# A graph attention layer and a masked attention: a new order of loads at the start, and new orders of work on every engine

## The edit

The loads of the start are issued in another order: before, x of graph 0, weights part 0, x of graph 1, weights parts 1 and 2, x of graphs 2 and 3, adjacency, constants, x of graphs 4 to 7. Now x of graph 0, weights part 0, x of graph 1, x of graphs 2 and 3, weights parts 1 and 2, constants, adjacency, x of graphs 4 to 7. The dense products of ones move: 9 in front of the first spread become 8, the 2 in front of the second features part of graph 0 go, and 5 and 1 come in front of the first features part of graphs 0 and 1. The places of all steps on all four engines and all PSUM banks are new; the steps themselves are as they were.

```diff
 PROGRAM = {
     "tensor": [
-        ("spread_a", (0, 1, 5, 7)),
-        ("features0", (2, 4, 10, 12, 18, 19, 20, 22)),
-        ("features1", (3, 6, 8, 9, 11, 46, 78, 83)),
-        ("features2", (13, 14, 16, 23, 25, 26, 43, 44)),
-        ("scores1", (15, 17, 21, 30, 34, 35, 49, 71)),
+        ("spread_a", (0, 1, 2, 3)),
+        ("features0", (4, 5, 6, 7, 21, 42, 43, 45)),
+        ("features1", (8, 9, 10, 11, 14, 17, 55, 58)),
+        ("features2", (12, 13, 18, 19, 20, 24, 28, 29)),
+        ("scores1", (15, 16, 23, 35, 38, 39, 40, 64)),
...
     "vector": [
-        ("x_lo", (0, 4, 7, 8, 10, 12, 13, 15)),
+        ("x_lo", (0, 3, 5, 6, 11, 12, 13, 18)),
         ("split_a", (1,)),
-        ("fold_heads", (2, 5, 9, 11)),
-        ("w_low0", (3,)),
-        ("masks", (6,)),
-        ("max1", (14, 17, 21, 27, 28, 30, 41, 55)),
-        ("fold_out", (16, 18, 20, 22)),
+        ("fold_heads", (2, 7, 8, 9)),
+        ("w_low0", (4,)),
+        ("masks", (10,)),
+        ("max1", (14, 16, 22, 29, 32, 33, 40, 49)),
+        ("fold_out", (15, 19, 21, 23)),
...
 FILL = {
-    ("spread_a", 0): 9,
-    ("features1", 0): 2,
+    ("spread_a", 0): 8,
+    ("features0", 0): 5,
+    ("features0", 1): 1,
 }
...
+            def load_chunk(c, part):
+                sp.dma_start(w_in[:, :, chunk[c]], part).then_inc(s_win[c], 16)
+
             load_x(0)
-            for c, part in enumerate((w_chunk0, w_chunk1, w_chunk2)):
-                sp.dma_start(w_in[:, :, chunk[c]], part).then_inc(s_win[c], 16)
-                if c == 0:
-                    load_x(1)
+            load_chunk(0, w_chunk0)
+            load_x(1)
             load_x(2)
+            load_chunk(1, w_chunk1)
+            load_chunk(2, w_chunk2)
+            sp.dma_start(const[:, :], consts).then_inc(s_const_in, 16)
             sp.dma_start(adj_i[:, :], adj).then_inc(s_adj, 16)
-            sp.dma_start(const[:, :], consts).then_inc(s_const_in, 16)
             load_x(3)
```

More of the change, by code:

```diff
@@ L11 @@
     "tensor": [
-        ("spread_a", (0, 1, 5, 7)),
[7 rows of a table removed]
-        ("features_out_a", (32, 47, 51, 64, 67, 89, 102, 118)),
-        ("features_out_b", (33, 48, 52, 65, 68, 91, 103, 119)),
[3 rows of a table removed]
[L25 to L30, removed]
[6 rows of a table removed]
@@ L37 @@
-        ("out_projection", (138, 145, 161, 167, 175, 185, 190, 191)),
+        ("spread_a", (0, 1, 2, 3)),
[7 rows of a table added]
+        ("features_out_a", (31, 47, 48, 68, 82, 86, 99, 100)),
+        ("features_out_b", (34, 51, 52, 71, 84, 93, 103, 105)),
[3 rows of a table added]
+        ("transpose_gat", (50, 69, 72, 87, 102, 106, 117, 120)),
+        ("ffn_up", (74, 92, 110, 124)),
+        ("ffn_down", (77, 78, 95, 97, 118, 119, 132, 133)),
+        ("transpose_x1", (90, 108, 121, 122, 134, 136, 152, 153)),
+        ("keys", (112, 126, 143, 160)),
@@ L38 @@
+        ("queries", (115, 130, 145, 159)),
[6 rows of a table added]
+        ("out_projection", (142, 151, 168, 169, 178, 184, 190, 191)),
     ],
     "scalar": [
-        ("x_hi", (0, 2, 6, 7, 11, 18, 19, 22)),
-        ("w_heads_hi", (1, 3, 5)),
[10 rows of a table removed]
-        ("attn_hi", (41, 42, 43)),
-        ("wo_out", (45, 66, 71, 93, 95, 120, 132, 147)),
[3 rows of a table removed]
[L57 to L60, removed]
@@ L61 @@
-        ("k_out", (134, 155, 168, 182)),
-        ("q_out", (137, 160, 174, 185)),
[3 rows of a table removed]
-        ("rb_out", (148, 161, 170, 178, 186, 190, 196, 201)),
-        ("p3t_out0", (156, 158, 171, 177, 183, 193, 198, 200)),
+        ("x_hi", (0, 2, 4, 5, 12, 16, 18, 24)),
+        ("w_heads_hi", (1, 7, 9)),
[6 rows of a table added]
+        ("attn_hi", (32, 42, 44)),
[4 rows of a table added]
+        ("wo_out", (49, 70, 72, 97, 113, 124, 131, 133)),
[3 rows of a table added]
+        ("exp_gat", (63, 83, 87, 112, 126, 132, 143, 146)),
+        ("gt_out", (76, 96, 99, 115, 130, 134, 147, 148)),
@@ L68 @@
+        ("hidden_out", (102, 123, 140, 153)),
+        ("x1t_hi_out", (121, 136, 149, 150, 161, 162, 177, 178)),
+        ("k_out", (142, 156, 168, 183)),
+        ("q_out", (145, 159, 171, 181)),
[4 rows of a table added]
+        ("rb_out", (163, 164, 175, 184, 185, 192, 196, 201)),
     ],
     "vector": [
-        ("x_lo", (0, 4, 7, 8, 10, 12, 13, 15)),
+        ("x_lo", (0, 3, 5, 6, 11, 12, 13, 18)),
         ("split_a", (1,)),
-        ("fold_heads", (2, 5, 9, 11)),
-        ("w_low0", (3,)),
-        ("masks", (6,)),
@@ L75 @@
-        ("max1", (14, 17, 21, 27, 28, 30, 41, 55)),
-        ("fold_out", (16, 18, 20, 22)),
[6 rows of a table removed]
-        ("late_masks", (38,)),
[11 rows of a table removed]
-        ("v_out", (112, 150, 181, 182, 211, 213, 220, 230)),
[4 rows of a table removed]
-        ("at_norm", (149, 157, 194, 198, 217, 231, 237, 240)),
[4 rows of a table removed]
-        ("final_norm", (158, 195, 205, 219, 229, 242, 250, 251)),
+        ("fold_heads", (2, 7, 8, 9)),
[3 more added lines that the diff above has]
+        ("fold_out", (15, 19, 21, 23)),
[6 rows of a table added]
@@ L106 @@
+        ("late_masks", (38,)),
[13 rows of a table added]
+        ("v_out", (132, 147, 191, 192, 198, 220, 221, 227)),
+        ("recip3", (137, 149, 168, 186, 199, 211, 222, 234)),
+        ("p3t_out1", (146, 162, 183, 189, 204, 216, 231, 236)),
+        ("at_norm", (159, 181, 200, 203, 217, 229, 238, 240)),
[4 rows of a table added]
+        ("final_norm", (176, 193, 218, 219, 232, 241, 250, 251)),
     ],
@@ L109 @@
         ("w_low2", (1,)),
-        ("x_beta", (2, 8, 11, 14, 17, 24, 31, 38)),
-        ("gat_b2", (3, 7, 9, 12, 18, 26, 32, 37)),
+        ("gat_b2", (2, 7, 9, 16, 22, 25, 28, 29)),
+        ("x_beta", (3, 8, 10, 15, 21, 24, 27, 30)),
         ("attn_lo", (4, 5, 6)),
[4 rows of a table removed]
[4 rows of a table added]
     ],
@@ L120 @@
 BANKS = {
[11 rows of a table removed]
-    "gat": (7, 3, 3, 2, 0, 7, 3, 5),
[13 rows of a table removed]
-    "hid": (5, 2, 3, 6),
-    "k": (1, 6, 6, 2),
-    "q": (0, 2, 7, 7),
[11 rows of a table added]
+    "gat": (3, 5, 3, 2, 1, 5, 2, 7),
[13 rows of a table added]
+    "hid": (1, 2, 0, 4),
+    "k": (5, 3, 6, 7),
+    "q": (1, 4, 7, 1),
 }
```

## What the kernel has to compute

```python
def _gat_heads(x, adj, W, a):
    O = W.shape[-1]
    Wh = jnp.einsum('bnf,hfo->bhno', x, W)
    f1 = jnp.einsum('bhno,ho->bhn', Wh, a[:, :O])
    f2 = jnp.einsum('bhno,ho->bhn', Wh, a[:, O:])
    e = f1[:, :, :, None] + f2[:, :, None, :]
    e = jnp.where(e > 0, e, 0.01 * e)
    e = jnp.where(adj[None, None] > 0, e, -1e9)
    attn = jax.nn.softmax(e, axis=-1)
    return jnp.einsum('bhnm,bhmo->bhno', attn, Wh)

def _L0(x, adj):                 # 4 heads of 256, then one of 256
    h = jax.nn.elu(_gat_heads(x, adj, W_heads, a_heads))
    h = jnp.transpose(h, (0, 2, 1, 3)).reshape(B, N, -1)
    out = jax.nn.elu(_gat_heads(h, adj, W_out[None], a_out[None])[:, 0])
    y = jnp.maximum(out @ w1 + b1, 0.0) @ w2 + b2 + out
    return layernorm(y) * ln_gamma + ln_beta

def _L1(h, adj):                 # masked attention, 8 heads of 32
    q, k, v = split_heads(h @ Wq.T + bq), split_heads(h @ Wk.T + bk), split_heads(h @ Wv.T + bv)
    scores = jnp.where(adj == 0, -jnp.inf, q @ k.T / sqrt(32))
    return merge_heads(softmax(scores) @ v) @ Wo.T + bo

x = layernorm(x + _L0(x, adj))   # x: 64 graphs of 128 nodes, 256 features
x = layernorm(x + _L1(x, adj))
```

## The kernel as it stood

| what | before |
| --- | --- |
| time, median of 3 runs | 171.59 us (171.38 to 172.65) |
| the profiled execution: its time, its span on the slowest core | 171.21 us, 169.6 us |
| TensorE products busy | 158.8 us (94% of the span) |
| ScalarE, VectorE, GpSimd busy | 120.0, 111.8, 38.4 us |
| granted TensorE clock, mean of the core | 0.995 |
| x of graphs 2 and 3 (256 KB): issued, time to landing | 4.05 us, 8.8 us |
| constants (67 KB): issued, time to landing | 5.47 us, 7.8 us |

### Its profile

One profiled execution on the slowest core, in us unless ns is written; L12 is line 12 of the kernel. 1 busy time (PEld: TensorE's weight loads), 2 busy tenths in 40 slices (PEclk: granted clock), 3 DMA queues, 4 the chain that ended last, 5 costly groups with the idle time before them and its releaser, 6 DMA issues.

```text
span 169.6 us, 4515 instructions; the slowest of 8 cores (168.0 to 169.6 us)
## 1 busy us (share of the span) xinstructions
PE 158.8 (94%) x1167; PEld 134.3 (79%) x1167; DVE 111.8 (66%) x337; ACT 120.0 (71%) x416; POOL 38.4 (23%) x57
## 2 busy tenths in 40 slices
PE   5998999999999999999999999999999989999960
PEld 2467989978987899889988898888878969877640
DVE  1468449962375536526986885994679887688673
ACT  4245589999999899489748256859728868879800
POOL 0034000200054000030464444355312241011012
PEclk9999999999999999999999999999999999999998
DMA  4899997000000000000000000000000001000002
GB/s 64 223 301 291 254 236 235 29 0 4 2 0 0 6 0 0 2 4 0 0 0 4 2 2 6 0 0 2 4 31 2 4 2 35 31 6 31 33 16 81
DMA packets 5128, 8.22 MB, mean 48 GB/s; under 512 B 432, under 2 KB 3824, under 8 KB 4976
## 3 DMA queue, kind: packets, MB, share of 16 engines
q1 hardware_dynamic: 5024, 7.87, 16.4%
q10 hardware_dynamic: 80, 0.07, 0.1%
HBM read 6.89 MB, written 1.05 MB: 47 GB/s over the span
## 4 chain that ended last, share of the span: by engine, by line
PE 75%; DVE 6%; issue 6%; DMA 5%; ACT 3%; SPq 2%; POOLq 0%; POOL 0%; DVEq 0%; ACTq 0%
PE psum L518 17%; PE psum L506 8%; DMA const<-consts 5%; PE psum L564 4%; PE psum L555 4%; PE psum L655 4%; PE psum L627 4%; DVE p3t_all L939 3%; PE psum L615 3%; PE psum L455 3%; PE psum L647 2%; PE psum L461 2%; PE psum L457 2%; PE psum L539 2%; PE psum L609 2%
## 5 line engine op out<-in xcount | busy, mean ns | idle before, releaser
L518 PE MATMUL psum<-wout,em_all 128*128 128x258 f32 x128 | 29.5, 381 | 0.0
L518 PEld LDWEIGHTS psum<-wout,em_all 128*128 128x128 f32 x128 | 23.8, 190 | 3.4 <-issue 0.2
L821 ACT ACTIVATE e_all<-psum,nb 128x128 f32<-128x128 f32 x64 | 22.6, 380 | 4.3 <-DVE nb L1042 4.2
L1134 POOL TENSOR_TENSOR rstd<-ve,neg_half 128x1 f32<-128x1 f32 x24 | 13.8, 577 | 40.5 <-DVE ve L990 40.5
L1124 POOL TENSOR_TENSOR gat<-gat,bias 128x256 f32<-128x256 f32 x8 | 6.1, 758 | 48.9 <-PE psum L539 48.9
L506 PE MATMUL psum<-p1t,wh 128*128 128x128 f32 x128 | 15.7, 277 | 0.1
L506 PEld LDWEIGHTS psum<-p1t,wh 128*128 128x128 f32 x128 | 15.0, 192 | 0.6 <-issue 0.4
L959 DVE SCALAR_TENSOR_TENSOR em_all<-em_all,psum 128x512 f32<-128x512 f32 x16 | 10.6, 683 | 5.5 <-ACT em_all L736 5.5
L821 ACT ACTIVATION_READ_ACCUMULATOR e_all<-psum,nb 128x1 f32 x64 | 14.1, 221 | 0.0
L696 ACT ACTIVATE wh<-psum 128x344 f32<-128x344 f32 x24 | 10.6, 456 | 4.5 <-PE psum L461 4.3
L1042 DVE TENSOR_REDUCE nb<-psum 128x4 f32<-128x512 f32 x16 | 10.6, 680 | 3.1 <-PE psum L615 3.1
(11 more groups left out here) (133 smaller groups left out, 401.7 us busy)
## 6 DMA issues: line engine op xcount, KB each, us to landing
wout<-w_out SPq DMA_DIRECT2D x1, 1024.0 KB, 12.2
xn<-x SPq DMA_DIRECT2D x1, 1024.0 KB, 17.8
out<-fin SPq DMA_DIRECT2D x8, 128.0 KB, 1.7
ffn_w<-w_ffn SPq DMA_DIRECT2D x1, 768.0 KB, 14.2
em_all<-w_chunk SPq DMA_DIRECT2D x2, 344.0 KB, 6.5
xt<-x_t SPq DMA_DIRECT2D x1, 512.0 KB, 8.4
gt<-w_attn SPq DMA_DIRECT2D x2, 256.0 KB, 10.6
row<-rows SPq DMA_DIRECT2D x1, 384.0 KB, 16.0
```

The costliest lines, as they stand in the source:

```text
L518: last = mm(dst, em[g % R_EM][:, t, :], wout[:, t, :], start=(t == 0), stop=(t == HT - 1))
L821: last = activation(e3[g % R_E3][:, i, :], tile(f"sc{r}", g)[:, t * N:(t + 1) * N], ACT.Exp, bias=nb3[g][:, i:i + 1], accum_out=sum3[g][:, ...
L1134: P.tensor_tensor(rstd[i][g][:, :], ve[i][g][:, :], neg_half[:, :], ALU.pow).then_inc(s_rstd[i], 1)
```

## Measured

The kernel now needs 0.79% less time.

| what | before | after |
| --- | --- | --- |
| time, median | 171.59 us (171.38 to 172.65, 3 runs) | 170.6 us (170.12 to 170.79, 9 runs) |
| ratio to the kernel before, with its 95% interval | | 0.9921 (0.9894 to 0.9948) |
| the profiled execution: time, span of the slowest core | 171.21 us, 169.6 us | 170.68 us, 169.0 us |
| shortest span of a core in it | 168.0 us | 166.2 us |
| TensorE busy on the slowest core | 158.8 us | 159.0 us |

The kernel is faster by 0.8% by the ratio, which counts seven executions of the kernel before, 171.38 to 172.98 us; the two medians of the table lie 1.0 us apart. Six more executions of the kernel before ran beside those of the changed one; two of them, of 190.3 and 192.5 us, are left out of the ratio as disturbed, and so are others of the kind in the experiments.

A forecast was written before the change was run, and what follows sets the result against it. TensorE, busy 19.52 of 20 us from 40 to 60 us, was taken as the bound. Scores 2.6 us earlier, less 0.4 us for late weights and a slow start, leave 2.2 us: 169.4 us, range 167.7 to 171.2.

The forecast's parts named there:

- what bounds the kernel: Stretch from 40 to 60 us: TensorE is busy 19.52 of 20 us, and runs without a gap from 15.57 us on.
- new orders that starve TensorE behind: Middle of the kernel: TensorE loses 3 us over the 150 us behind, kernel takes 172.4 us; chance of slower 0.10.
- the start of the scores: First scores on TensorE: forecast at 19.8 us instead of 22.38 us, 2.6 us earlier.
- the start of the sum: Features start near 8.7 us, behind spreads and five dense products; graph 0's first part takes about 1.2 us.
- a second step: First part of the features, graphs 1 to 3: 0.97 us each, run while the weights' second part is on its way.
- The 0.4 us that the forecast took off: Start of the kernel: allowance for late weights and a slow start, leaving 2.2 us to reach the end.

## Looking back

### Why the prediction was right about the direction and too high about the gain

**The main cause of the measured gain of 0.8%** (ratio 0.9921; medians 170.6 and 171.6 us) is that x of graphs 2 and 3 both arrives and is asked for before the second part of the head weights, so that no core falls far behind at the start. It takes both halves of the change. With the new loads alone in the kernel before, it took 172.2 us (ratio 1.0025); with everything changed but the loads the ratio was 1.0017; with both it is 0.9921. Either half alone leaves a core far behind: with the new loads alone one waited 1.57 us for the first part of the weights at the slow level and started its first scores at 23.95 us, with the old loads one waited 2.44 us for x and started them at 25.3 us. In the changed kernel the latest core starts them at 22.15 us. The ratios show that both halves are needed; how they act is read from one traced execution of each kernel. Whether the constants, which moved ahead of the adjacency in the same edit, have a share was not run apart. A smaller part lies behind the first scores: the slowest core takes 146.9 us from there to the end, for 147.2 us before. The products of ones behind the spreads (`spread_a`) have no part in the gain: without them the ratio was 0.9916.

**Right: what bounds the kernel.** The forecast said that TensorE is full from about 15 us on, so that what is saved ahead of the first scores reaches the end. So it was in the changed kernel: on the quickest core the scores started 2.8 us ahead of the slowest one's, and it ended 2.8 us earlier. The forecast also named, as the way to a slower kernel, new orders that starve TensorE behind, and gave it a small chance; it did not come, and from the scores to the end the slowest core took 0.3 us less than before.

**Wrong: the start of the scores, forecast at 19.8 us, was 22.15 us on the core that sets the time, 0.23 us earlier than before instead of 2.6 us.** The step that failed is the start of the sum: that the features start at 8.7 us, and that the five products of ones make their first product fast. On the slowest core TensorE ran those five at 0.42 us each, the features started at 9.77 us (1.1 us late), and their first product took 1.85 us instead of 1.2 us (0.65 us more). The 8.7 us were too early by the rows of the kernel before already: its slowest core could have started the features at 7.03 us (7.31 us less a wait of 0.28 us), and ahead of them now stand not three but four more products of ones (13 for 9), 1.7 us at the slow pace, and two more spreads, some 1 us by an estimate from the 1.98 us that four take on the slowest core: 9.7 us together. Then a second step missed: the forecast left no gap before graph 2. Graph 1's product, one product of ones and the gap behind took 1.7 us instead of 0.97 us, as ScalarE evicts graph 0 before it splits x of graph 2 (0.7 us more). The three sum to 2.4 us; the products behind took 0.1 us less than forecast, and the miss is 2.35 us. The 0.4 us that the forecast took off for late weights and a slow start did not cover it.

**Why it seemed right, and what was luck.** Four cores of eight did start near the forecast. On the quickest, the five products took 0.22 us each, the first features product 1.16 us, and the scores started at 19.4 us. But there the features started at 7.69 us, 1.0 us ahead of the forecast, and the 0.7 us before graph 2 were lost all the same: two misses that nearly cancel. The forecast was worked out from one core and priced a step that has two outcomes near the better one, while the time is the worst of eight. In each of the nine executions at least one core took 168.5 us or more, and 32 of the 72 core spans were 168.3 us or more; no span lies between 167.9 and 168.3 us.

**What shows that it was this.** With 13 products of ones ahead of the spreads, in place of 8 there and 6 behind, all eight cores had the fast pace before the features and the scores started at 19.0 to 20.3 us. With ScalarE's split of the attention weights also moved behind work that doesn't need them, all cores took 166.2 to 167.7 us and the kernel 169.3 us (ratio 0.9869, 0.9845 to 0.9893). So what was forecast for the change came once the slow start was removed from the slowest cores. How much of this is the moved split is open: before it was moved, the earliest core waited 2.08 us for those weights, a limit that the forecast had not named and that the start at 22 us had hidden, but the two ratios hardly differ (0.9874 and 0.9869), and the move alone was not run. In the kernel before, 13 products brought nothing (ratio 1.0006): there the quick cores spent what they won in waits for loads, 1.99 us on one of them.

**A part of the gain that was not forecast.** The slowest core's first scores came only 0.23 us earlier, yet the median fell by 1.0 us and the ratio by 0.8%. One part is the 0.3 us behind the scores. Another is that long executions are missing. Of 36 executions of the kernel before that ran beside the experiments, 13 took 172.4 to 173.1 us, each with a core at 170.8 to 171.5 us, and the others 171.1 to 172.0 us, with a median of 171.4 us. The changed kernel had none of the kind in nine, and its median is 0.8 us below that of the quick ones. Why one core falls behind in the kernel before was not traced in it. Two kernels near it were: with the new loads alone, a core at 171.3 us had waited 1.57 us for the first part of the weights at the slow level; in the changed kernel with its loads put back, a core at 172.2 us had waited 2.44 us for x and then run at a granted clock of 0.50 for 5 us and more. With 13 products of ones the kernel before still had such executions (173.05 and 173.06 us), so a late fast level at the very start is not all of it.

The time, 170.6 us, lies in the range given, 167.7 to 171.2 us; the gain, forecast at 2.2 us or 1.3%, was 0.8%.

### What to carry to other kernels

Where eight cores run one program and the time is the slowest's, look at the first microseconds of several cores before pricing a saving at the start, and price it at the worst of them. In this kernel it paid to put the dense products in one unbroken run ahead of thin ones (the spreads have 64 rows), not behind them: 13 ahead of the spreads made all cores quick, 8 ahead and 5 behind only some. It paid only with the new loads and orders; in the kernel before, the time won went into waits. And when a stretch is shortened, look in every engine's order for the next load that it will now reach too early.

### What the runs showed of the hardware

- The same program with the same first eight products of ones left half of the cores at the slow level of TensorE (0.42 us for 512 columns) until 10 to 11 us and the others fast (0.22 us) from about 6 us on. The spans of the cores say that which ones are slow changes from execution to execution.
- Products of ones of 3.6 us in front of the 64-row spreads gave this split; 13 products, a run of 4.3 to 5.7 us, gave the fast pace behind the spreads on all eight cores in the three executions traced.
- The column of the granted clock did not show it: it reads 1.00 between 5 and 8 us on both core 0 and core 4, whose paces differ by a factor of two. In the first microseconds the distance between starts is the better reading. Later the column does show it: 0.50 from 14 to 19 us on the core that had waited 2.44 us for x.
- The same kind of wait had two outcomes in one execution: behind 2.44 us TensorE was slow, behind 1.44 to 1.64 us three other cores stayed fast, and behind 1.76 us one was slow for a time.
- A cast of 128 by 128 elements took 1.17 us on VectorE at 13.35 us in the kernel before, in the middle of GpSimd's subtractions (11.18 to 14.43 us), and 0.23 us in the changed kernel at 18.09 us, behind them (14.32 to 17.59 us). On seven of the eight cores there the cast began during the subtractions and ended 0.1 us behind them, taking 1.0 to 1.7 us; on core 3 it took 0.28 us and ended at 11.41 us, about where the first of the two subtractions (9.66 to 12.91 us) gave way to the second. So the cast looks held until a subtraction ends. Other VectorE work in the same stretch kept its 0.42 us, and no run isolated the cause.
